# Score banks in pairs, one shared bank, and the near values' sum on VectorE in a fused attention and expert layer

**Profiler page.** How to read it: one execution, slowest core, us unless ns; L and a number is a source line. 1 busy time by engine, 2 the same in 40 slices (tenths; PEclk the granted TensorE clock), 3 DMA queues, 4 the chain that set the end, 5 groups by cost and what they waited for, 6 DMA issues and landing times. The chain is left out here.

```text
span 750.6 us, 13424 instructions
## 1 busy us (share of the span) xinstructions
PE 613.2 (82%) x3892; PEld 263.4 (35%) x3892; DVE 616.1 (82%) x1110; ACT 391.0 (52%) x754; POOL 475.9 (63%) x446
## 2 busy tenths in 40 slices
PE   0435778998899889988999899989997977798697
PEld 0211233333433343434333433343333322232366
DVE  6639889979798889887997899799978999989511
ACT  1200455666467646763676467646764544466221
POOL 6244566959676967695869687868785786309000
PEclk9957799999999999998999999999998998999799
DMA  5445151146114601461135203520352013001011
GB/s 167 133 127 169 50 198 48 48 156 216 35 48 164 220 32 45 163 216 41 36 144 206 79 33 119 216 96 33 120 211 102 33 38 153 29 30 44 14 57 56
DMA packets 38516, 77.44 MB, mean 103 GB/s; under 512 B 3347, under 2 KB 22419, under 8 KB 38486
## 3 DMA queue, kind: packets, MB, share of 16 engines
q1 hardware_dynamic: 37110, 75.84, 28.8%
q10 hardware_dynamic: 1376, 1.23, 0.6%
HBM read 61.79 MB, written 14.75 MB: 102 GB/s over the span
## 5 line engine op out<-in xcount | busy, mean ns | idle before, releaser
L702 ACT ACTIVATE PT<-st_bank 128x512 f32<-128x512 f32 x512 | 295.8, 598 | 185.3 <-PE st_bank L474 175.2
L988 DVE TENSOR_REDUCE neg_max<-s_bank 128x1 f32<-128x512 f32 x384 | 256.6, 680 | 80.5 <-PE s_bank L461 80.1
L459 PE MATMUL s_bank<-K,Q 128*128 128x512 bf16 x384 | 153.7, 401 | 79.7 <-DVE neg_max L988 59.0
L472 PE MATMUL st_bank<-Q,K 128*128 128x512 bf16 x512 | 198.6, 389 | 4.5 <-ACT PT L702 3.8
L486 PE MATMUL pv_bank<-PT,vaug 128*9 128x512 f32 x1024 | 138.2, 613 | 1.1 <-ACT PT L702 0.9
L834 POOL TENSOR_TENSOR qk_prod<-k_near,nat 128x1152 f32<-128x1152 f32 x32 | 86.6, 2707 | 65.8 <-DVE near_qk L968 59.5
L459 PEld LDWEIGHTS s_bank<-K,Q 128*128 128x128 bf16 x384 | 37.7, 98 | 240.6 <-DVE neg_max L988 169.2
L474 PE MATMUL st_bank<-band_b,ident_b 128*128 128x136 bf16 (+1 forms) x512 | 115.1, 225 | 0.0
L874 POOL TENSOR_TENSOR v_near<-v_near,rest_data 128x1152 f32<-128x1152 f32 x32 | 78.8, 2495 | 49.6 <-DMA v_near<-v_rows 49.6
L859 POOL TENSOR_TENSOR pv_prod<-v_near,near_p 128x1152 f32<-128x1152 f32 x32 | 70.1, 2192 | 50.3 <-ACT near_p L729 47.9
L461 PE MATMUL s_bank<-band_b,ident_b 128*128 128x132 bf16 (+1 forms) x384 | 87.8, 229 | 0.0
(11 more groups left out here) (166 smaller groups left out, 869.0 us busy)
## 6 DMA issues: line engine op xcount, KB each, us to landing
k_near<-k_rows SPq DMA_DIRECT2D x16, 1152.0 KB, 6.7
v_near<-v_rows SPq DMA_DIRECT2D x8, 2304.0 KB, 8.0
Q<-q_parts_dram SPq DMA_DIRECT2D x32, 288.0 KB
K<-k_parts_dram SPq DMA_DIRECT2D x96, 96.0 KB
q_parts_dram<-q_parts SPq DMA_DIRECT2D x24, 128.0 KB, 4.5
k_parts_dram<-k_parts SPq DMA_DIRECT2D x24, 128.0 KB, 2.6
k_rows<-nat SPq DMA_DIRECT2D x8, 256.0 KB, 2.3
v_rows<-nat SPq DMA_DIRECT2D x8, 256.0 KB, 2.7
```

Of the source, the lines that this page charges most:

```text
L459: pe.matmul(bank[:, :], Q[:, q, g, n * P:(n + 1) * P], K[:, q, g, :], start=True, stop=True)
L472: pe.matmul(bank[:, :], K[:, q, g, n * P:(n + 1) * P], Q[:, q, g, :], start=True, stop=True)
L702: act.activation(PT[:, n, g, :], st_bank[u % 2][:, :], ACT.Exp).then_inc(S["exp_ready"], 1)
L988: dve.tensor_reduce(neg_max[:, q % 2, u // TB, u % TB:u % TB + 1], max_bank(q, u)[:, :], AX.X, ALU.max, negate=True)\
```

**Starting point.**

- time, median of three: 754.84 us (753.87 to 755.05)
- span of the profiled execution: 750.6 us
- TensorE busy: 613.2 us (82%)
- VectorE busy: 616.1 us (82%)
- ScalarE busy: 391.0 us (52%)
- GpSimd busy: 475.9 us (63%)
- VectorE busy from 558 to 641 us: 79.57 of 83.00 us
- VectorE busy from 641 to 700 us: 54.44 of 59.00 us
- VectorE busy from 700 to 751 us: 10.94 of 51.00 us

**Task.**

```python
xn = _layernorm(x, axis=-1)
# attention, per head:  q = (xn @ Wq + bq) * SCALING, k = xn @ Wk + bk, v = xn @ Wv + bv
attn_weights = jnp.einsum('btd,bsd->bts', q, k)
attn_weights = attn_weights + _rel_to_abs(jnp.einsum('btd,md->btm', q, rel_k[0]))
attn_probs = jax.nn.softmax(attn_weights, axis=-1)
attn_output = jnp.einsum('bts,bsd->btd', attn_probs, v)
attn_output = attn_output + jnp.einsum('btm,md->btd', _abs_to_rel(attn_probs), rel_v[0])
...
# experts: gates are a softmax over 8, the top 2 kept; each expert takes its 256 best positions of each batch
x = x + attention(xn) + experts(xn)
```

**Change tried.** The banks are two pairs for scores (`s_pair`, two banks each), two for transposed scores, one for the product with the values, and one, `m`, for all else. VectorE reduces a pair with one instruction. Projections, transposes and the relative logits of a batch all go through `m`, one after the other, at new places among the units (`between`). The near logits are laid out with the offsets innermost; VectorE reads the relative logits from PSUM itself, without ScalarE's copy. The row maximum is two small reductions on VectorE; the second half of its split, the sum of the halves, the subtraction from the near logits and the end of the attention go to GpSimd, and the sum of the near values' products goes from GpSimd's tree to VectorE.

```diff
-        s_bank = [ctx.enter_context(nc.psum_tensor(f"s_bank{i}", [P, T], fp32)) for i in range(2)]
+        s_pair = [ctx.enter_context(nc.psum_tensor(f"s_pair{i}", [P, 2, T], fp32)) for i in range(2)]
...
-        m0 = ctx.enter_context(nc.psum_tensor("m0", [P, T], fp32))
-        m1 = ctx.enter_context(nc.psum_tensor("m1", [P, T], fp32))
-        m2 = ctx.enter_context(nc.psum_tensor("m2", [P, T], fp32))
+        m = ctx.enter_context(nc.psum_tensor("m", [P, T], fp32))
...
             def s_unit(b, q, u):
...
+                if u % 2 == 0:
+                    wait(pe, S["max_ready"], PAIRS * (QUADS * b + q) + u // 2 - 1)
                 g, n = u // TB, u % TB
-                bank = max_bank(q, u)
+                bank = s_pair[u // 2 % 2][:, u % 2, :]
...
+            def between(b, q, u, last):
...
+                if not last:
+                    if (q, u) == (0, 1):
...
+                        transposes_xn(b + 1)
+                    if (q, u) == (0, 3):
+                        pe.wait_ge(S["xnT_ready"], b + 2)
+                        project_T(m, 0)
+                    if (q, u) == (0, 7):
+                        pe.wait_ge(S["qkT_ready"], 2 * (b + 1) + 1)
+                        wait(pe, S["o_raw_ready"], QUADS * b)
+                        project_T(m, 1)
+                    if (q, u) == (0, 10):
+                        pe.wait_ge(S["cT_ready"], cT_before + 1)
+                        project(m, 0)
+                    if (q, u) in ((0, 12), (0, 14), (1, 0)):
+                        n = ((0, 12), (0, 14), (1, 0)).index((q, u)) + 1
+                        pe.wait_ge(S["nat_ready"], TB * (b + 1) + n)
+                        project(m, n)
...
+                    if (q, u) == (2, 3):
...
+                        relative(m, 0)
+                    if (q, u) == (2, 9):
+                        pe.wait_ge(S["cT_ready"], cT_before + 1)
+                        relative(m, 1)
+                if u == 5:
...
+                        transpose_o(b, q - 1)
+                if u == (9, 9, 7, 9)[q]:
...
+                        transpose_c(b, q + 1)
...
+                if (q, u) == (3, 7) and not first:
+                    pe.wait_ge(S["o_raw_ready"], o_before + 1)
+                    transpose_attn(b - 1, m)
+                if (q, u) == (3, 12) and not first:
...
+                    project_out(b - 1, m)
...
-                        if u == 4:
+                        if u == (9, 9, 7, 9)[q]:
...
+            def second_part(b, q):
+
+                hs = slice(q * G, q * G + G)
+                pool.wait_ge(S["row_max_ready"], 2 * (QUADS * b + q + 1))
+                pool.tensor_tensor(c_parts[:, 1, :, :], neg_c[:, :, :], c_parts[:, 0, :, :], ALU.subtract)\
+                    .then_inc(S["c_ready"], 1)
+                pool.wait_ge(S["c_ready"], QUADS * b + q + 1)
+                pool.tensor_tensor(c_used[:, :, hs], c_parts[:, 0, :, :].rearrange("p g n -> p n g"),
+                                   c_parts[:, 1, :, :].rearrange("p g n -> p n g"), ALU.add).then_inc(S["c_used_ready"], 1)
...
             def near_values(b, n):
...
-                own.did(pool.tensor_tensor(pv_prod[:, :, :].rearrange("p j (h d) -> p (j h) d", d=D),
-                                           v_near[:, n, :].rearrange("p (m d) -> p m d", d=D), p_rep, ALU.mult))
-                own.settle()
-                for half in (4, 2, 1):
-                    own.did(pool.tensor_tensor(pv_prod[:, 0:half, :], pv_prod[:, 0:half, :], pv_prod[:, half:2 * half, :], ALU.add))
-                    own.settle()
-                pool.tensor_tensor(near_v[:, n, :], pv_prod[:, 0, :], pv_prod[:, J - 1, :], ALU.add).then_inc(S["near_v_ready"], 1)
+                wait(pool, S["near_v_ready"], TB * b + n - 1)
+                p_rep = near_p[:, n, :, :].rearrange("p h (j o) -> p j h o", o=1).to_broadcast([P, J, H, D])
+                pool.tensor_tensor(pv_prod[:, n % 2, :, :].rearrange("p j (h d) -> p j h d", d=D),
+                                   v_near[:, n, :].rearrange("p (j h d) -> p j h d", j=J, d=D), p_rep, ALU.mult)\
+                    .then_inc(S["pv_prod_ready"], 1)
...
-            def max_unit(b, q, u):
-                dve.wait_ge(S["s_ps"], QUADS * UNITS * b + UNITS * q + u + 1)
-                dve.tensor_reduce(neg_max[:, q % 2, u // TB, u % TB:u % TB + 1], max_bank(q, u)[:, :], AX.X, ALU.max, negate=True)\
+            def max_pair(b, q, k):
+                dve.wait_ge(S["s_ps"], PAIRS * (QUADS * b + q) + k + 1)
+                g, n = 2 * k // TB, 2 * k % TB
+                dve.tensor_reduce(neg_limits[:, q, g, n:n + 2, 0], s_pair[k % 2][:, :, :], AX.X, ALU.max, negate=True)\
                     .then_inc(S["max_ready"], 1)
...
+            def row_maximum(b, q):
+
+                own.settle()
+                dve.wait_ge(S["max_ready"], PAIRS * (QUADS * b + q + 1))
+                wait(dve, S["c_used_ready"], QUADS * b + q)
+                limits = neg_limits[:, q, :, :, :].rearrange("p g n i -> p (g n) i")
+                dve.tensor_reduce(neg_c[:, :, :].rearrange("p g n -> p (g n)"), limits, AX.X, ALU.min)\
+                    .then_inc(S["row_max_ready"], 1)
+                wait(dve, S["cT_ps"], QUADS * b + q)
+                dve.tensor_reduce(c_parts[:, 0, :, :].rearrange("p g n -> p (g n)"), limits, AX.X, ALU.min)\
+                    .then_inc(S["row_max_ready"], 1)
...
+            def sum_near_values(b, n):
+
+                dve.wait_ge(S["pv_prod_ready"], TB * b + n + 1)
+                if n == 0:
+                    wait(dve, S["o_ready"], b)
+                dve.tensor_reduce(near_v[:, n, :], pv_prod[:, n % 2, :, :].rearrange("p j e -> p e j"), AX.X, ALU.add)\
+                    .then_inc(S["near_v_ready"], 1)
...
-            NEAR_QK_AT = ((1, 10), (1, 12), (2, 6), (2, 8))
+            NEAR_QK_AT = ((1, 13), (2, 1), (2, 7), (2, 11))
...
+                        if (q, u) in ((3, 1), (3, 4), (3, 8), (3, 11)):
+                            sum_near_values(b, (1, 4, 8, 11).index(u))
```

More of the change, by code:

```diff
@@ L45 @@
 UNITS = G * TB
+PAIRS = UNITS // 2
 NPROJ = 3 * E + NEXP
@@ L354, in _ @@
             pack(zero, 0, 0)
-            load_k_near_half(zero, 1)
-            for q in (1, 2):
-                pack(zero, q, 0)
+            save_kv(zero)
+            pack(zero, 1, 0)
+            wait(sp, S["pads_written"], 64)
+            load_k_near(zero)
+            pack(zero, 2, 0)
             save_xnT(zero)
@@ L363, in body @@
                 nxt = after(b)
+                pack(b, 3, line(b, units))
                 if not first:
                     load_v_near(b)
-                pack(b, 3, line(b, units))
                 if not last:
                     save_xnT(nxt)
+                    save_parts(nxt)
+                    pack(nxt, 0, line(b, units, UNITS))
                     save_kv(nxt)
                     load_k_near(nxt)
-                    save_parts(nxt)
-                    for q in range(QUADS - 1):
+                    for q in (1, 2):
                         pack(nxt, q, line(b, units, UNITS * (q + 1)))
@@ L414, in project, with project_T, relative @@
                     .then_inc(S["nat_ps"], 1)
-            def project_T(b, n):
-                pe.wait_ge(S["nat_ready"], TB * b + 3 + n)
-                pe.matmul((m1, m2)[n][:, :], wcat[:, n * E:(n + 1) * E], xnT[:, :], start=True, stop=True)\
+            def project_T(bank, n):
+                pe.matmul(bank[:, :], wcat[:, n * E:(n + 1) * E], xnT[:, :], start=True, stop=True)\
                     .then_inc(S["qkT_ps"], 1)
[L422 to L433, removed]
+            def relative(bank, k):
+                for n in (2 * k, 2 * k + 1):
+                    at_edge = n in (0, TB - 1)
+                    cols = bank[:, (n - 2 * k) * JH:(n - 2 * k + 1) * JH]
+                    ins = pe.matmul(cols, qT[:, n * P:(n + 1) * P], ek_block[:, :, :].rearrange("p h j -> p (h j)"),
+                                    start=True, stop=not at_edge)
+                    if at_edge:
+                        ins = pe.matmul(cols.rearrange("p (h j) -> p h j", j=J), ident[:, :],
+                                        edge[:, n // (TB - 1), :].rearrange("p (j h) -> p h j", h=H), start=False, stop=True)
                 ins.then_inc(S["rel_ps"], 1)
@@ L439, in s_unit @@
                     pe.wait_ge(packed[q], 16 * PACK_DMAS * (b + 1))
[L440 to L456, removed]
+                if u % 2 == 0:
+                    wait(pe, S["max_ready"], PAIRS * (QUADS * b + q) + u // 2 - 1)
                 g, n = u // TB, u % TB
-                bank = max_bank(q, u)
-                pe.matmul(bank[:, :], Q[:, q, g, n * P:(n + 1) * P], K[:, q, g, :], start=True, stop=True)
+                bank = s_pair[u // 2 % 2][:, u % 2, :]
+                pe.matmul(bank, Q[:, q, g, n * P:(n + 1) * P], K[:, q, g, :], start=True, stop=True)
                 cols, mask = band_columns(n)
```

(166 more changed lines are left out.)

348 lines of the change are left out of this document (125 added, 223 removed).

**Outcome.** The edit cost 12.1% of the run time.

The kernel with the change takes 844.29 us (842.26 to 848.93), against 754.94 us in the same job: a ratio of 1.121, 95% interval 1.117 to 1.125. The profiled execution has a span of 847.1 us, 96.5 more than before.

| stretch | before, us | after, us | difference |
|---|---|---|---|
| set-up, to the first quad of batch 0 | 77.7 | 85.4 | +7.7 |
| batch 0 | 81.5 | 80.1 | -1.3 |
| batches 1 to 5 | 379.8 | 455.1 | +75.3 |
| batches 6 and 7, experts | 211.6 | 226.5 | +14.9 |

What follows compares the result with a forecast made beforehand. TensorE was to bound each batch's first two quads, VectorE having been busy without a gap in the last two. Net 3.5 us a batch, 21 over six, plus perhaps 8 at the end: 754.8 less 29, about 726 us, range 704 to 756.

Steps and rivals of the forecast that it cites:

- TensorE sets the pace of the first two quads of a batch: First two quads: TensorE's 41.7 us less some 3 us of later products, plus shared-bank waits, about 41 us; 6 us gained.
- the last two quads, which get the products and the sums, take 32.5 us: Last two quads of a batch: 29.8 us before, about 32.5 us with moved products and sums, so 2.7 us lost.
- the estimated 1.5 to 2.3: VectorE, last quad: each strided reduction of 1152 values takes 1.5 to 2.3 us, 6 to 9 us a batch.
- GpSimd stays below VectorE and TensorE: GpSimd loses its tree, takes attention's finish and maximum's subtraction (estimated 3.8 us a batch), and stays below VectorE and TensorE.
- The prediction's own case for a slower kernel: One-bank users wait for copies, 18 times a batch at 0.5 us, GpSimd late: 12 us lost against 9; slower 0.16.
- VectorE gets lighter: Around the last two batches, where selection keeps VectorE 96% busy from 558 to 641 us: perhaps 8 us more gained.
- the prediction's sum: VectorE per batch: 10 us removed, 1.5 back, 3.8 to GpSimd, some 2 saved by pairs, 6 to 9 of sums added.

**Why the prediction was wrong.**

The forecast was 726 us, and the measured time is 844.29, against 754.94 before. The main cause is the trip of the next batch's key and value windows through memory, which now ends too late: with their later loads left out, so that all batches use the windows of the first, the kernel took 770.97 us, 73 us less. The second cause is the sum of the near values' products on VectorE: with GpSimd's tree put back beside that it took 739.41 us, 32 us less again. With the windows loaded in every batch, and the order of steps changed on GpSimd and in the DMA queue, the tree gave 32 us as well (823.09 to 791.35).

- *That TensorE sets the pace of the first two quads of a batch, 41 us, so that 6 us are gained.* This step failed. It took the longest busy time and some waits on the one bank as the length of the stretch, and put every trip through memory at nothing without a reason. The stretch took 50.9 us with TensorE busy 37.9. With the windows loaded once it takes 40.7, so the 41 fits the kernel without that trip, in part by luck: TensorE is busy 36.5 us there, where the prediction counted 38.7, and idle 4.2, where it allowed some 2. A trip has an earliest start, the end of the projections, and a fixed use, in the second half of the second quad. Before, the key windows were asked for 17.9 us after the batch's first quad began, now 39.5 us after it. Three things delay them: keys and values are projected last through the one bank and are copied 19.7 us after that beginning, where before they were already being stored at 14.6; GpSimd splits the keys behind a wait of 9.3 us for the value windows, whose load is now issued behind the packing of the fourth quad; and the DMA queue stores keys and values behind the packing of the next batch's first quad. VectorE wanted the products 41.0 us after the first quad began in both kernels; it had them then in the kernel before and 7.9 us late in the new one.
- *The waits behind it.* VectorE reads its queue in order, so its wait held the score banks and TensorE stood 7.5 us; the granted clock was 0.50, the 1.2 GHz level, behind the pause, and 0.85 over the third quad. The third quad took 18.5 us, and 16.5 at a clock of 1.00 with the windows loaded once. A 512-column product is recorded with 0.61 us right behind the pause and 0.39 us ahead of it. The Trainium skill (TensorE: Matmul & The Clock Gate, Part 1: The HAM clock gate) says that a monitor of TensorE's activity passes all or half of its 2.4 GHz; the trace agrees.
- *Whether one misplaced step is at fault.* With the split of the keys moved ahead of the first addition to the value windows on GpSimd the kernel took 802.90 us, 41 us less than the change; with keys and values stored ahead of the split parts 823.28 us, 21 us less; with both only 823.09 us, since then TensorE waited up to 5.6 us for the packed keys instead. Shown is that the windows' trip costs 73 us where it stands. Not shown is how that divides between the trip's lateness and the load on the memory path, since leaving the loads out also took 33 of 77 MB away; the kernel before moved the same 77 MB without VectorE waiting for the products, so the amount alone is not the cause. The kernel before was not run with the windows loaded once, so its 754.94 us and the 739.41 us are no fair comparison. Nor was it tried whether some order brings both trips home, for instance the load of the value windows ahead of the packing, as before, or keys and values projected first.
- *That the last two quads, which get the products and the sums, take 32.5 us.* The work was well sized: VectorE is busy 32.9 us there, and a sum takes 2.14 us, inside the estimated 1.5 to 2.3. The step failed in adding the two quads up: all four sums, 8.6 us, stand in the last, which the kernel before had filled with VectorE's work, while in the third VectorE is busy only 13.5 of 18.5 us. In the last quad TensorE is held up behind VectorE in turn: beside one of the sums it is busy 1.00 of 4.00 us, with a wait of 2.4 us for the one bank, whose copy VectorE makes only behind the sum, and then the clock is 0.50 for 4 us. With the windows loaded once the two quads still take 38.4 us at a clock of 0.96, and with the tree back on GpSimd 33.3 us at 1.00.
- *That GpSimd stays below VectorE and TensorE.* True of its busy time, 48.8 us of 92 in a batch, and no argument: the second half of the row maximum stood behind three additions and came 4.3 us late for TensorE. The prediction's own case for a slower kernel, 775 us, had named this late step, and beside it waits at every user of the one bank (it counted 18 in a batch; the kernel has 19). Waits at the bank were small: in the first quad, with eight of the users, TensorE is busy 18.3 of 18.6 us, and one user a batch waits 2.4 us, in the last quad, a wait that is gone with the tree back on GpSimd. More came of the bank by another way, the late start of the trips.
- *That VectorE gets lighter, which gives 8 us in the last two batches.* VectorE lost 6.1 us a batch, as the prediction's sum had it, but from batch 6 to the end the kernel lost 14.9 us.
- The set-up's 7.7 us were neither forecast nor tried.

**What to carry to other kernels.**

Before a stretch is shortened or its steps are reordered, list the transfers that leave and come back within it: when the data are ready, which in-order queues they pass, and when the first engine asks for them; a busy share shows none of it. Work moved to an engine is priced in the quad where it lands, against the engine that limits that quad, and not over the batch. When two trips share one queue, putting one first can make the other late, so an order is judged with both deadlines in hand.

**What the runs showed of the hardware.**

- A store's time to landing went by what was issued ahead of it in the same queue. The 256 KB of values took 8.5 us (median) where they were stored right behind the packing, whose single issues hold 288 KB and 96 KB, and still 8.2 us there without the later window loads; they took 2.7 us in the kernel before and 2.6 us with the stores put ahead of the packing.
- A sum on VectorE over an axis with a step of 512 bytes took 2.14 us for 1152 values, 1.86 ns each; one over neighbouring values took 0.74 us for 576, 1.28 ns each. The sum of the near probabilities over 576 values fell from 1.14 to 0.74 us when its offsets became neighbours.
- An addition of two 128x256 bf16 tiles on VectorE took 2.72 us while GpSimd was multiplying (in the kernel with the order changed on GpSimd and in the DMA queue) and 0.28 us while GpSimd was idle (with the windows loaded once). The pair's reduction from PSUM took 1.21 us beside such a multiplication and 1.23 us with GpSimd idle. The Trainium skill (GPSIMD Engine Reference, Key points) says that the two share SBUF interfaces and contend where VectorE has two SBUF inputs; these rows agree.
